# Last stage of a decoder layer: GpSimd adds x to the scaled down product for three of four batches, with VectorE's order shifted around it

## The chip, the cores and the metric

One core of one Trainium2 chip runs the whole layer in one launch. The metric is device microseconds of that core, lower is better; kernels are compared by the median of their runs.

## The reference

Input x is (4, 512, 128) in float32, the context (4, 77, 128). Three blocks follow each other, each added to its input and then layer-normalised: causal self attention with 16 heads, cross attention with 8 heads, and a feed-forward block whose activations and weights are fake-quantised to 8 bits. Only the end of the last one matters here:

```python
h = _act_fake_quant(jax.nn.silu(gate) * up, clip_down[0])       # one scale over all of h
return jnp.einsum('bsi,hi->bsh', h, _weight_fake_quant(w_down)) # 352 -> 128
...
x = _layernorm(x + _L0_ffn_ref(x, ...), axis=-1)
```

The scale of h needs the maximum of |h| over all four batches, so nothing of this last stage starts before the stage ahead of it has ended for all of them.

## The kernel before

Each engine has its own program, and engines meet at semaphores. Tokens lie on the 128 partitions; a batch is T = 4 tiles of 128 tokens, 512 columns of float32 in X. In the last stage, B = 4 batches go through these steps (batch number b from 0):

- ScalarE, `h_steps` (L632): h times the inverse scale plus a constant that rounds it, 128x1536, into one of two buffers; `hround`. From batch 2 on it waits for `hq_ready` of the batch two before.
- VectorE, `h_quant` (L1032, L1034): subtracts the constant and clamps on both sides, to bf16; `hq_ready`.
- TensorE (L1322): 12 products of the quantised h with w_down into one of two PSUM banks; `down_psum`. From batch 2 on it waits until the bank's last reader is done.
- VectorE, `last_norm`: the product L1040 of the bank with a row of scales, into a buffer `y` (one of two, in the tile PT); the sum L1042 of `y` into X; then the statistics: four bn_stats (L681), four bn_aggr (L675) and eps added (L677); `var3_ready`.
- GpSimd (L488): rstd of the batch, (var + eps) to the power -0.5, 128x4; `rstd3_ready`.
- VectorE, `last_shift` (L1053): -mean times rstd, 128x4; `shift3_ready`.
- ScalarE (L644): four writes of X times rstd plus shift, in place; `y_ready`.
- SP (L386): one store of the batch.

All orders are written out by hand. VectorE: h_quant(0), h_quant(1), then for each b last_norm(b), h_quant(b + 2), last_shift(b). ScalarE: h_steps(0), h_steps(1), then for each b h_steps(b + 2) and the four writes of b behind `shift3_ready`; so h_steps(3) stands behind the writes of batch 0. GpSimd has only the four rstd steps. Each engine takes its instructions in this order; one that waits holds up all behind it.

Of the kernel before, what the change touches and what calls it, by code (L numbers as in the profile page):

```python
# [9 lines left out]
ALU = mybir.AluOpType  # L10
AX = mybir.AxisListType

P = 128
# [13 lines left out]
def decoder_kernel(nc, x, ctx_in, w_qkv, q_scale, k_scale, w_out, wq, wk, wv, wo, bo,  # L27
                   clip_x, clip_down, w_gate, w_up, w_down, out):
    B, S, D = x.shape
    M = ctx_in.shape[1]  # L30
    T = S // P
# [24 lines left out]
    with es:  # L56
        def sb(name, shape, dt=F32):
            return es.enter_context(nc.sbuf_tensor(name, shape, dt))

        def sem(name):  # L60
            return es.enter_context(nc.semaphore(name))


        X = sb("X", [P, NT, D])
# [76 lines left out]
        out_row = sb("out_row", [P, D])  # L141
# [12 lines left out]
        silu = PT_flat[:, 0:2 * S].rearrange("p (a n) -> p a n", a=2)  # L154
# [8 lines left out]
        banks = es.enter_context(nc.psum_tensor("banks", [P, 3, 512], F32))  # L163
# [53 lines left out]
        gu_psum, silu_ready, h_ready = sem("gu_psum"), sem("silu_ready"), sem("h_ready")  # L217
        hscale_ready, hround, hq_ready = sem("hscale_ready"), sem("hround"), sem("hq_ready")
        down_psum = sem("down_psum")
        res3_ready, var3_ready, rstd3_ready, shift3_ready, y_ready, stored = (  # L220
            sem("res3_ready"), sem("var3_ready"), sem("rstd3_ready"), sem("shift3_ready"), sem("y_ready"),
            sem("stored"))
        round_ready = sem("round_ready")

        PREP = 26
        FPREP = 3
# [14 lines left out]
        def order():  # L241
# [39 lines left out]
            for n in range(FPREP):  # L281
                at += [(40.3 + 4 * n, "fw_quant", n), (43.3 + 4 * n, "fwT", n)]
            return [(kind, n) for _, kind, n in sorted(at)]

        ORDER = order()
# [104 lines left out]
        def _(pool):  # L390
# [26 lines left out]
            for kind, n in ORDER:  # L417
# [18 lines left out]
                elif kind == "qkv":  # L436
                    b, t = divmod(n, T)
# [43 lines left out]
                    x_steps(3)  # L481
            for b in range(B):

                mv3, rstd3 = ((mv1, rstd1), (mv2, rstd2))[b % 2]
                pool.wait_ge(var3_ready, b + 1)
                if b >= 2:
                    pool.wait_ge(y_ready, b - 1)
                pool.tensor_tensor(rstd3[:, :], mv3[:, :, 1], neg_half[:, 0:T], ALU.pow).then_inc(rstd3_ready, 1)  # L488
# [160 lines left out]
        def _(dve):  # L649
            v = nc.vector  # L650
            steps = 0

            def after(ins):

                nonlocal steps
                steps += 1
                ins.then_inc(dve_step, 1)
                dve.wait_ge(dve_step, steps)

            def tiles(b):  # L660
                return X[:, b * T:(b + 1) * T, :]
# [17 lines left out]
            def variance(stat, mv, views, eps):  # L679
                for j, view in enumerate(views):  # L680
                    last = v.bn_stats(stat[:, j, :], view)  # L681
                after(last)
                return moments(stat, mv, len(views), eps)
# [6 lines left out]
            def x_views(b):  # L690
                return [X[:, b * T + t, :] for t in range(T)]
# [337 lines left out]
            def h_quant(b):  # L1029
                hq = HQ[:, :, b * S:(b + 1) * S].rearrange("p c (a n) -> p a c n", a=2)  # L1030
                dve.wait_ge(hround, b + 1)
                after(v.tensor_scalar(hq, hq_f[:, b % 2, :, :].rearrange("p c (a n) -> p a c n", a=2), ROUND, QMAX,  # L1032
                                      ALU.subtract, ALU.min))
                v.tensor_scalar(hq, hq, -QMAX - 1.0, None, ALU.max).then_inc(hq_ready, 1)  # L1034

            def last_norm(b):
                mv, stat, rstd = ((mv1, stat1, rstd1), (mv2, stat2, rstd2))[b % 2]
                dve.wait_ge(down_psum, b + 1)
                y = silu[:, b % 2, :].rearrange("p (t d) -> p t d", t=T)
                after(v.tensor_tensor(y, banks[:, b % 2, :].rearrange("p (t d) -> p t d", t=T),  # L1040
                                      out_row[:, :].unsqueeze(1).broadcast_to([P, T, D]), ALU.mult))
                v.tensor_tensor(tiles(b), tiles(b), y, ALU.add).then_inc(res3_ready, 1)  # L1042
                dve.wait_ge(res3_ready, b + 1)
                if b >= 2:
                    dve.wait_ge(shift3_ready, b - 1)
                variance(stat, mv, x_views(b), LN_EPS).then_inc(var3_ready, 1)

            def last_shift(b):
                mv, rstd = ((mv1, rstd1), (mv2, rstd2))[b % 2]
                dve.wait_ge(rstd3_ready, b + 1)  # L1050
                if b >= 2:
                    dve.wait_ge(y_ready, b - 1)
                v.scalar_tensor_tensor(shift3[:, b % 2, :], mv[:, 0:T, 0], -1.0, rstd[:, 0:T], ALU.mult,  # L1053
                                       ALU.mult).then_inc(shift3_ready, 1)

            h_quant(0)
            h_quant(1)
            for b in range(B):
                last_norm(b)
                if b + 2 < B:  # L1060
                    h_quant(b + 2)
                last_shift(b)

        @block.tensor
        def _(pe):
# [133 lines left out]
            for kind, n in ORDER:  # L1199
# [16 lines left out]
                elif kind == "qkv":  # L1216
                    b, t = divmod(n, T)
# [4 lines left out]
                elif kind == "turn":  # L1222
                    b, j = divmod(n, HP)
# [28 lines left out]
                elif kind == "cross":  # L1252
                    tile, a = divmod(n, 2)
                    b, t = divmod(tile, T)
# [12 lines left out]
                elif kind == "cross_out":  # L1267
                    b = n // T
# [46 lines left out]
            for b in range(B):  # L1315
                pe.wait_ge(hq_ready, b + 1)
                if b >= 2:
                    pe.wait_ge(res3_ready, b - 1)
                for t in range(T):
                    for c in range(IC):  # L1320
                        r = IROWS[c]
                        last = pe.matmul(banks[:, b % 2, t * D:(t + 1) * D],  # L1322
                                         HQ[0:r, c, b * S + t * P:b * S + (t + 1) * P], wdT[0:r, c, :],
                                         start=(c == 0), stop=(c == IC - 1))
                last.then_inc(down_psum, 1)
# [24 lines left out]
```

## Time and profile before

| | us |
|---|---|
| median of 3 runs | 316.49 |
| lowest, highest | 315.68, 321.51 |
| the profiled execution, whole time | 315.63 |
| its span, first to last instruction | 313.9 |
| VectorE busy in the span | 191.2 (61%) |
| GpSimd busy in the span | 105.5 (34%) |

The profile is of one execution. Times in its rows are microseconds from the start of the span; durations with the word ns or above 100 in a row of a group are nanoseconds. PE is TensorE, PEld its weight load, DVE VectorE, ACT ScalarE, POOL GpSimd, SP the queue of the stores. A row of the timeline gives start, duration, engine, line, operation, what it writes and reads, and, in brackets, how long the engine was idle before and what ended this. Several instructions of a line in a row are merged (x4).

### The profile page before, as it was taken

To read this page: it belongs to the slowest core of one execution; us is meant where nothing else is said; L and a number is where in the kernel's file an instruction comes from. 1 tells how busy PE (TensorE), PEld (TensorE's weight loads), DVE (VectorE), ACT (ScalarE), POOL (GpSimd) and SP (SyncE) were. 2 spreads that over 40 slices of the span, in tenths; PEclk is the share of its full clock that TensorE was granted. 3 is DMA by queue.
4 is the path that set the end of the run, shared out by engine and by line. 5 is a ranking of instruction groups with operands and counts; after the bars stand their busy time and mean duration, and the time that the engine had idled before them with its cause. 6 is when DMAs were issued, how large, how long until landed. Compare 5 with 4: busy or idle time off the path is not lost.

```text
span 313.9 us, 4642 instructions
## 1 busy us (share of the span) xinstructions
PE 211.9 (68%) x1528; PEld 118.1 (38%) x1529; DVE 191.2 (61%) x566; ACT 168.4 (54%) x268; POOL 105.5 (34%) x172
## 2 busy tenths in 40 slices
PE   1687977768749988974989777987636823631510
PEld 0355752123322546342355443545324622211410
DVE  0488679202598996579864356552547644785972
ACT  1174667477845568663676666764101402774343
POOL 6130244131660254256143424453111413421221
PEclk9999997699985999978799979998857975895555
DMA  4700143993007700000850000000000000000022
GB/s 132 205 0 3 40 118 87 149 199 74 1 2 135 132 3 2 0 4 0 160 110 0 3 2 0 0 2 0 3 1 0 0 0 0 0 2 0 1 67 67
DMA packets 37460, 13.38 MB, mean 43 GB/s; under 512 B 25859, under 2 KB 37051, under 8 KB 37435
## 3 DMA queue, kind: packets, MB, share of 16 engines
q1 hardware_dynamic: 36680, 12.51, 18.3%
q10 hardware_dynamic: 755, 0.55, 0.7%
q8 instruction: 14, 0.23, 0.3%
q14 instruction: 11, 0.09, 0.1%
HBM read 4.45 MB, written 2.31 MB: 22 GB/s over the span
## 4 chain that ended last, share of the span: by engine, by line
PE 33%; DVE 27%; issue 10%; ACT 8%; POOL 6%; POOLq 0%; ACTq 0%; DVEq 0%
PE avb L1142 7%; PE banks L1274 5%; PE banks L1087 5%; PE banks L1256 4%; PE ring L1131 4%; DVE X L687 3%; DVE stat L681 2%; PE banks L1220 2%; ACT PT L510 2%; DVE smax L885 2%; PE ring L1309 1%; DVE qkn L696 1%; DVE mv L675 1%; POOL rstd L488 1%; DVE ssum L959 1%
## 5 line engine op out<-in xcount | busy, mean ns | idle before, releaser
L510 ACT ACTIVATE PT<-ring 128x1024 f32<-128x1024 f32 x64 | 64.9, 1021 | 35.6 <-PE ring L1131 35.4
L425 POOL TENSOR_SCALAR_AFFINE_SELECT PT<-PT 128x256 f32<-128x256 f32 (+1 forms) x96 | 46.4, 516 | 16.1 <-ACT PT L513 16.1
L1142 PE MATMUL avb<-PT,v_aug 128*32 128x128 f32 (+3 forms) x512 | 44.9, 472 | 2.2 <-POOL PT L425 2.2
L1131 PE MATMUL ring<-QK 51*128 51x384 bf16 (+3 forms) x256 | 37.1, 329 | 4.2 <-ACT PT L510 3.6
L457 POOL TENSOR_TENSOR s<-s,srec 128x616 f32<-128x616 f32 x12 | 14.6, 1217 | 54.1 <-DVE srec L961 54.1
L1131 PEld LDWEIGHTS ring<-QK 51*128 51x128 bf16 x256 | 10.8, 96 | 35.5 <-issue 20.2
L1142 PEld LDWEIGHTS avb<-PT,v_aug 128*32 128x32 f32 x512 | 14.0, 114 | 21.5 <-issue 15.6
L1087 PE MATMUL banks<-ident,X 128*128 128x128 f32 x32 | 7.0, 357 | 22.2 <-DVE X L687 15.0
L1256 PE MATMUL banks<-A,late 128*128 128x308 f32 x52 | 20.4, 508 | 0.0
L513 ACT ACTIVATE PT<-ring 128x512 f32<-128x512 f32 x32 | 19.1, 597 | 1.6 <-PE ring L1131 1.6
L1274 PE MATMUL banks<-VO,late 128*128 128x128 f32 (+1 forms) x120 | 17.5, 296 | 3.6 <-ACT late L595 3.6
L443 POOL COPY v_aug<-qkv_nat 128x128 f32<-128x128 f32 x16 | 4.5, 296 | 41.8 <-ACT qkv_nat L526 27.0
L1220 PE MATMUL banks<-w_qkv_sb,xT 128*128 128x384 f32 x32 | 16.2, 611 | 3.4 <-DVE xT L908 2.6
L669 DVE BATCH_NORM_STATS2 stat<-qkv_nat 128x6 f32<-128x128 f32 x32 | 7.8, 285 | 16.7 <-ACT qkv_nat L526 16.6
L1274 PEld LDWEIGHTS banks<-VO,late 128*128 128x128 f32 (+1 forms) x120 | 15.3, 202 | 5.6 <-ACT late L595 5.6
L566 ACT ACTIVATE oT_sb<-avb 128x512 f32<-128x512 f32 x16 | 9.6, 597 | 12.3 <-PE avb L1142 12.3
L885 DVE TENSOR_REDUCE smax<-banks 128x4 f32<-128x308 f32 x26 | 12.2, 470 | 5.9 <-PE banks L1256 5.9
L959 DVE TENSOR_REDUCE ssum<-s 128x8 f32<-128x616 f32 x12 | 9.5, 791 | 10.1 <-ACT s L581 10.1
L687 DVE TENSOR_SCALAR X<-X,mv,rstd 128x128 f32<-128x128 f32 x32 | 12.0, 444 | 5.7 <-POOL rstd L461 3.4
L526 ACT ACTIVATE qkv_nat<-banks 128x384 f32<-128x384 f32 x16 | 7.9, 492 | 13.0 <-PE banks L1220 12.8
L810 DVE RECIPROCAL rden<-banks 128x16 f32<-128x16 f32 x16 | 3.9, 245 | 15.7 <-PE banks L1087 15.7
L1256 PEld LDWEIGHTS banks<-A,late 128*128 128x128 f32 x52 | 9.6, 212 | 10.4 <-issue 8.8
(181 smaller groups left out, 436.3 us busy)
## 6 DMA issues: line engine op xcount, KB each, us to landing
X<-in_x_dram SPq DMA_DIRECT2D x4, 256.0 KB, 7.4
VO<-vo_d SPq DMA_DIRECT2D x4, 256.0 KB
out_dram<-X SPq DMA_DIRECT2D x4, 256.0 KB, 2.3
vo_d<-late SPq DMA_DIRECT2D x2, 308.0 KB
vo_d<-s SPq DMA_DIRECT2D x2, 308.0 KB
QK<-NS SPq DMA_TRANSPOSE x24, 3.4
wk_sb<-in_L_xattn_Wk_dram SPq DMA_DIRECT2D x1, 256.0 KB, 7.9
wv_sb<-in_L_xattn_Wv_dram SPq DMA_DIRECT2D x1, 256.0 KB, 8.9
```

What stands on the lines that cost most here:

```text
L425: last = pool.affine_select(out=v, in_=v, pattern=[[0, v.shape[1]], [1, P]], compare_op=ALU.is_ge, fill=0.0, base=0, channel_multiplier=-1)
L457: pool.tensor_tensor(pr, pr, srec[:, :].unsqueeze(2).broadcast_to([P, CH, M]), ALU.mult).then_inc(p2_ready, 1)
L510: nc.scalar.activation(PT[:, s % NPT, 1024 * r:1024 * r + w], ring[:, n % 2, 0:w], ACT.Exp).then_inc(probs_ready, 1)
L513: nc.scalar.activation(PT[:, s % NPT, 2048:2560].rearrange("p (a n) -> p a n", a=2), ring[:, n % 2, :].rearrange("p (a n) -> p a n", a=2)[ ...
L687: last = v.tensor_scalar(view, view, mv[:, j, 0:1], rstd[:, j:j + 1], ALU.subtract, ALU.mult)
L885: after(v.tensor_reduce(smax[:, a, :], sc, AX.X, ALU.max))
L1087: last = pe.transpose(to[:, t * P:(t + 1) * P], view, ident[:, :])
L1131: last = pe.matmul(ring[:, n % 2, 512 * a + col:512 * a + col + S - kt * P], QK[at, b % 2, 1, j, kt * P:(kt + 1) * P], QK[at, b % 2, 0, j, ...
L1142: last = pe.matmul(avb[32 * j:32 * j + 32, kt * P:S], v_aug[:, b % 2, kt, h * VW:h * VW + 32], PT[:, (2 * u + j // 2) % NPT, col:col + S - ...
L1220: pe.matmul(take("qkv", n)[:, 0:3 * D], xT[:, t * P:(t + 1) * P], w_qkv_sb[:, :], start=True, stop=True).then_inc(qkv_psum, 1)
L1256: pe.matmul(take("cross", n)[:, 0:CM // 2], x1T[:, t * P:(t + 1) * P], A[:, b, a * (CM // 2):(a + 1) * (CM // 2)], start=True, stop=True). ...
L1274: last = pe.matmul(work[:, 0:D], p2T_of(n)[0:r, c, :], VO[0:r, b, c, :], start=(c == 0), stop=(c == CHUNKS - 1))
```

## The change

For batches 0 to 2 the sum of X and `y` moves from VectorE (L1042) to GpSimd, ahead of the rstd step of the same batch in GpSimd's order; for batch 3 it stays on VectorE. `last_norm` is split: `last_product` makes `y`, `last_stats` makes the statistics and waits for the sum, wherever it was made. VectorE's order becomes h_quant(0), h_quant(1), last_product(0), h_quant(2), and then for each b: last_stats(b), last_product(b + 1), last_shift(b), h_quant(b + 3). TensorE's wait for its bank is on the product (`y_scaled`) instead of the sum (`res3_ready`). The programs of ScalarE and SP are the same.

```diff
@@ gpsimd
             for b in range(B):
 
+                if b + 1 < B:
+                    pool.wait_ge(y_scaled, b + 1)
+                    pool.tensor_tensor(X[:, b * T:(b + 1) * T, :], X[:, b * T:(b + 1) * T, :],
+                                       silu[:, b % 2, :].rearrange("p (t d) -> p t d", t=T), ALU.add).then_inc(y_added, 1)
                 mv3, rstd3 = ((mv1, rstd1), (mv2, rstd2))[b % 2]
                 pool.wait_ge(var3_ready, b + 1)
@@ vector
-            def last_norm(b):
+            def last_product(b):
+
+                dve.wait_ge(down_psum, b + 1)
+                if 2 <= b < B - 1:
+                    dve.wait_ge(y_added, b - 1)
+                y = silu[:, b % 2, :].rearrange("p (t d) -> p t d", t=T)
+                v.tensor_tensor(y, banks[:, b % 2, :].rearrange("p (t d) -> p t d", t=T),
+                                out_row[:, :].unsqueeze(1).broadcast_to([P, T, D]), ALU.mult).then_inc(y_scaled, 1)
+                dve.wait_ge(y_scaled, b + 1)
+                if b == B - 1:
+                    v.tensor_tensor(tiles(b), tiles(b), y, ALU.add).then_inc(last_added, 1)
+
+            def last_stats(b):
                 mv, stat, rstd = ((mv1, stat1, rstd1), (mv2, stat2, rstd2))[b % 2]
-                dve.wait_ge(down_psum, b + 1)
-                y = silu[:, b % 2, :].rearrange("p (t d) -> p t d", t=T)
-                after(v.tensor_tensor(y, banks[:, b % 2, :].rearrange("p (t d) -> p t d", t=T),
-                                      out_row[:, :].unsqueeze(1).broadcast_to([P, T, D]), ALU.mult))
-                v.tensor_tensor(tiles(b), tiles(b), y, ALU.add).then_inc(res3_ready, 1)
-                dve.wait_ge(res3_ready, b + 1)
+                if b == B - 1:
+                    dve.wait_ge(last_added, 1)
+                else:
+                    dve.wait_ge(y_added, b + 1)
                 if b >= 2:
                     dve.wait_ge(shift3_ready, b - 1)
                 variance(stat, mv, x_views(b), LN_EPS).then_inc(var3_ready, 1)
@@
             h_quant(0)
             h_quant(1)
+            last_product(0)
+            h_quant(2)
             for b in range(B):
-                last_norm(b)
-                if b + 2 < B:
-                    h_quant(b + 2)
+                last_stats(b)
+                if b + 1 < B:
+                    last_product(b + 1)
                 last_shift(b)
+                if b + 3 < B:
+                    h_quant(b + 3)
@@ tensor
                 if b >= 2:
-                    pe.wait_ge(res3_ready, b - 1)
+                    pe.wait_ge(y_scaled, b - 1)
```

## Rows read from the trace of the kernel before

**Rows 1.** Busy time of each engine in a stretch of the last stage.
```profile
core 0: us, PE busy (x) PEld busy (x) DVE busy (x) ACT busy (x) POOL busy (x), PEclk, DMA share, GB/s
291.40:309.50 18.10, 4.36 (x36) 3.57 (x36) 14.46 (x52) 6.66 (x15) 5.02 (x4) 0.50 0.15 44
```

**Rows 2.** Waits from 284 us on: us in total, times, longest.
```profile
DVE shift L1053 <- POOL rstd L488: 2.6, 3, 1.1
DVE NS L1032 <- ACT PT L632: 1.9, 2, 1.5
```

**Rows 3.** Timeline of VectorE, 291 to 309.6 us.
```profile
291.40 0.69 DVE L1040 TENSOR_TENSOR PT<-banks,out_row 128x512 f32<-128x512 f32 x1
292.12 0.69 DVE L1042 TENSOR_TENSOR X<-X,PT 128x512 f32<-128x512 f32 x1
292.85 0.87 DVE L681 BATCH_NORM_STATS2 stat<-X 128x6 f32<-128x128 f32 x4
...
294.17 0.17 DVE L677 TENSOR_SCALAR mv<-mv 128x4 f32<-128x4 f32 x1
294.25 0.95 DVE L1032 TENSOR_SCALAR NS<-PT 128x1536 bf16<-128x1536 f32 x1
295.24 0.56 DVE L1034 TENSOR_SCALAR NS<-NS 128x1536 bf16<-128x1536 bf16 x1
296.11 0.16 DVE L1053 SCALAR_TENSOR_TENSOR shift<-mv,rstd 128x4 f32<-128x4 f32 x1 [0.31 <-POOL rstd L488]
...
299.55 0.96 DVE L1032 TENSOR_SCALAR NS<-PT 128x1536 bf16<-128x1536 f32 x1 [0.42 <-ACT PT L632]
300.54 0.56 DVE L1034 TENSOR_SCALAR NS<-NS 128x1536 bf16<-128x1536 bf16 x1
...
308.00 0.17 DVE L677 TENSOR_SCALAR mv<-mv 128x4 f32<-128x4 f32 x1
```

**Rows 4.** Timeline of ScalarE, 284 to 310 us.
```profile
286.51 5.03 ACT L632 ACTIVATE PT<-QK,round_col,xscale 128x1536 f32<-128x1536 f32 x3 [4.29 <-DVE xscale L988]
296.31 1.65 ACT L644 ACTIVATE X<-X,shift,rstd 128x128 f32<-128x128 f32 x4 [4.76 <-DVE shift L1053]
297.86 1.66 ACT L632 ACTIVATE PT<-QK,round_col,xscale 128x1536 f32<-128x1536 f32 x1
```

**Rows 5.** Groups of GpSimd over the span: busy us, mean ns, idle before.
```profile
L457 POOL TENSOR_TENSOR s<-s,srec 128x616 f32<-128x616 f32 x12 | 14.6, 1217 | 54.1 <-DVE srec L961 54.1
...
L478 POOL TENSOR_TENSOR QK<-PT 96x512 f32<-96x512 f32 x4 | 5.1, 1265 | 12.2 <-ACT PT L622 12.2
```

**Rows 6.** Instructions of L465: shortest, median and longest in ns.
```profile
L465 POOL TENSOR_SCALAR PT<-X,xscale x3: 692/747/895, 261.8 to 271.7; 128x512 f32<-128x512 f32 x3
```

**Rows 7.** Timeline of all engines, 83.86 to 84.0 us.
```profile
82.27 1.65 POOL L434 TENSOR_TENSOR rstd<-mv,neg_half 128x8 f32<-128x8 f32 x1 [0.88 <-DVE mv L677]
...
83.87 0.64 POOL L425 TENSOR_SCALAR_AFFINE_SELECT PT<-PT 128x512 f32<-128x512 f32 x1
...
83.94 0.70 DVE L696 SCALAR_TENSOR_TENSOR qkn<-qkv_nat,rstd,scale_row 128x128 f32<-128x128 f32 x1 [1.77 <-POOL rstd L434]
```

**Rows 8.** Timeline of VectorE, 16.8 to 16.9 us.
```profile
16.71 0.34 DVE L696 SCALAR_TENSOR_TENSOR qkn<-qkv_nat,rstd,scale_row 128x128 f32<-128x128 f32 x1
```

**Rows 9.** Timeline of all engines, 261.6 to 263.6 us.
```profile
261.65 0.49 DVE L1000 TENSOR_SCALAR PT<-X,xscale 128x512 f32<-128x512 f32 x1
261.80 0.90 POOL L465 TENSOR_SCALAR PT<-X,xscale 128x512 f32<-128x512 f32 x1 [4.86 <-DVE gscale L996]
262.17 0.80 DVE L1001 TENSOR_SCALAR PT<-PT 128x512 f32<-128x512 f32 x1
```

**Rows 10.** Timeline of all engines, 18.3 to 20 us.
```profile
18.57 0.43 DVE L713 CAST NS<-qkn 128x512 bf16<-128x512 f32 x1
...
18.72 1.15 POOL L434 TENSOR_TENSOR rstd<-mv,neg_half 128x4 f32<-128x4 f32 x1 [0.86 <-DVE mv L677]
19.04 0.69 DVE L714 TENSOR_TENSOR resid<-qkn,NS 128x512 f32<-128x512 f32 x1
```

**Rows 11.** Timeline of GpSimd, 291 to 309.6 us.
```profile
294.42 1.66 POOL L488 TENSOR_TENSOR rstd<-mv,neg_half 128x4 f32<-128x4 f32 x1 [10.86 <-DVE mv L677]
...
308.24 1.01 POOL L488 TENSOR_TENSOR rstd<-mv,neg_half 128x4 f32<-128x4 f32 x1 [3.13 <-DVE mv L677]
```

More of the change, by code:

```diff
@@ L219, in decoder_kernel @@
         down_psum = sem("down_psum")
-        res3_ready, var3_ready, rstd3_ready, shift3_ready, y_ready, stored = (
-            sem("res3_ready"), sem("var3_ready"), sem("rstd3_ready"), sem("shift3_ready"), sem("y_ready"),
+        var3_ready, rstd3_ready, shift3_ready, y_ready, stored = (
+            sem("var3_ready"), sem("rstd3_ready"), sem("shift3_ready"), sem("y_ready"),
             sem("stored"))
         round_ready = sem("round_ready")
+        y_scaled, y_added, last_added = sem("y_scaled"), sem("y_added"), sem("last_added")
         PREP = 26
```

## The prediction

> **What bounds the kernel now.** Read the last stage alone; the diff touches nothing ahead of it. The stretch sums come first: from the first product of this stage to the last shift, 18.1 us, VectorE is busy for 14.46 us, ScalarE for 6.66, GpSimd for 5.02, TensorE for 4.36 [rows 1]. So VectorE is the engine to relieve, but it also idles for some 3.6 us. The waits say where: 2.6 us behind GpSimd's rstd (the shift waits) and, of the two waits of the quantise step on ScalarE, one inside the stretch [rows 2]. Then VectorE in order of time [rows 3]: product L1040, sum L1042, statistics L681 to L677, quantise L1032 and L1034, shift L1053, then the next batch. I number batches 0 to 3. The reader is to see two things there. First, the quantise step of batch 2 (0.95 + 0.56 us) runs while GpSimd makes rstd of batch 0, so that idle time is already filled. Second, the quantise step of batch 3 waits: it starts at 299.55, when ScalarE's rounding L632 ends, and this rounding stands behind ScalarE's four writes L644 of batch 0, which wait for shift(0) [rows 3, 4]. So there is a chain: shift(0), L644, L632, quantise(3). From the end of shift(0) at 296.27 to the end of quantise(3) at 301.10 it takes 4.83 us, and VectorE can't shorten it.
>
> **What the change does to VectorE's load.** Three sums (L1042, 0.69 us and a gap of 0.03 each, 2.16 us in all) leave VectorE [rows 3]. Three adds of 128x512 appear on GpSimd. That add is not in the trace. Nearest is L478, a two-input multiply of 96x512: 1.265 us. A two-input multiply of 128x616, where one input repeats a column, took 1.217 [rows 5]. From below, the one-input step L465 of 128x512 took 0.692 at best [rows 6]; from above, if the time went with partitions, 1.265 x 128/96 = 1.69. I take 1.26, as L478 has the same columns and two full inputs. None is below nothing: the sum has to be made somewhere, and statistics wait for it.
>
> The Trainium skill (GPSIMD Engine Reference, Performance versus the Vector engine) measures such an add at 1.96 times VectorE's time. As an estimate from that page, 0.69 x 1.96 is 1.35 us, which would make the sum below some 0.3 us longer; L478 speaks for 1.26.
>
> **Do the two engines run beside each other?** In this trace often not. After a GpSimd rstd step ended at 83.92, GpSimd went straight on with L425 (83.87, 0.64 us), and VectorE's L696, released by that same rstd, took 0.70 us; the same instruction elsewhere took 0.34 [rows 7, 8]. It ends 0.13 us behind L425: it stood until GpSimd was done. Likewise around 262: L465 on GpSimd took 0.90 instead of 0.692 and ended at 262.70, and VectorE's L1001, begun at 262.17 in the gap behind L1000, ended 0.27 us later [rows 6, 9]. So they take turns by whole instructions, and GpSimd's waiting one goes first when VectorE's ends. There are exceptions: rstd steps of 4 columns. L714, a sum with two SBUF inputs, took 0.69 inside such a step, no more than L1042 alone [rows 3, 10].
>
> The Trainium skill (SBUF — State Buffer, Who interferes with whom) states this as an exclusive lock on a port pair that VectorE and GpSimd share, held for the whole instruction, by fast VectorE modes and by VectorE instructions with two SBUF inputs. L425 against L696 agrees, 0.70 for 0.34 us [rows 7, 8]; the rstd step against L714 does not [rows 10]. By the rule taken to the letter, the sum of batch 3 would wait for the rstd of batch 2 as well, some 0.5 us more.
>
> **The new order, step by step.** Until 292.09 (end of product(0)) nothing changes.
>
> Quantise(2) now follows product(0) directly; its input is ready, since the third rounding ended at 286.51 + 5.03 = 291.54 [rows 4]. L1032 starts at 292.12 and ends at 293.08. GpSimd's add(0) is released at 292.17 (0.08 behind VectorE, as rstd behind L677) and stands behind L1032; then it runs to about 293.08 + 1.26 - 0.13 = 294.21 (L465 too saved some 0.13 of its start while it waited). L1034 stands behind it and needs some 0.4 more: 294.63. Had L1034 gone first, the sum would be 0.2 us more. Only now statistics(0) start: 294.55 to 296.04, at 1.49 us a block (292.85 to 294.34) [rows 3]; an instruction with no wait starts some 0.08 before the last one's recorded end, as L1032 does behind L677. Before, they ended at 294.34. So the cover for add(0) is quantise(2), but the two don't overlap, they add up: 1.7 us later.
>
> Product(1) goes beside rstd(0): it reads PSUM and one SBUF row, and TensorE made its input long before. Rstd(0) no longer collides with a quantise step and takes 1.01 instead of 1.66 [rows 11]: 296.11 to 297.12. Next on GpSimd's queue is add(1), free to go, since product(1) ended at 296.65. Shift(0) on VectorE, two SBUF inputs, is released by the same rstd: the very situation of L425 and L696. I expect shift(0) to stand until add(1) ends, 297.08 + 1.26 = 298.34, and to end at 298.42; before 296.27. This is +2.15.
>
> Behind shift(0) hangs the chain of 4.83 us: quantise(3) ends at 303.25. The new order puts it ahead of statistics(1), product(2) and shift(1) in VectorE's queue. Before, statistics(1) ran while ScalarE was at it. Add(1) is thus covered completely, but VectorE has nothing to do for some 3 us. TensorE's products don't matter, nor does its new wait, on the product instead of the sum: down(2) gets its input at 294.6, down(3) at 303.3, and both are wanted 5 us later or more. The wait of product(2) for add(0) is long met.
>
> From there: statistics(1) to 304.66; rstd(1) 304.74 to 305.75, with product(2) beside it; add(2) stands behind rstd(1) on GpSimd, although product(2) is done by 305.3, and ends at 306.97; statistics(2) 307.00 to 308.49; product(3) and its sum on VectorE, 1.33 more, to 309.82, with rstd(2) beside them; shift(2) to 309.90; statistics(3) to 311.31. Before, from 301.10 to 308.17 it was 7.07 us; now 8.06, which is +1.0: the two moved waits (rstd(1), then add(2)) are on the path in full, and the two sums saved there don't pay for them. After statistics(3) all is as before: rstd, shift, four writes, one store. The store of batch 2 comes some 3 us ahead of the last, as now, so SP's queue isn't in the way.
>
> **Sum.** +2.15 + 1.0 = +3.15 us on a span of 313.9 and a time of 315.63: 318.8. The median of the runs shown, 316.49, stands 0.86 above this execution; with it, 319.6. I say 319.2, between them.
>
> **Rivals.**
> - No taking of turns at all: add(0) runs beside quantise(2) (292.17 to 293.43), statistics(0) start 1.0 us earlier, and shift(0) doesn't wait for add(1), another 1.1. Then +1.05: 316.7 to 317.5. Against it stand the turns that L1001 and L696 took [rows 7 to 9].
> - Only shift(0) escapes, because it has 4 columns (L714 beside the rstd step is the argument for small things passing): +2.0, 317.6 to 318.5.
> - The add costs with partitions, 1.69: three adds on the path, 3 x 0.43, +4.4: 320.0 to 320.9.
> - Slower by over 2% (over 6.3 us): the only free price is the add's. All three are on the path, so it needs 1.06 more on each: 2.3 us, 4.5 ns a column, where the trace has at most 2.5 (L478). From there it decides.
> - It is faster, by the load: 2.16 us less on VectorE, 313.5 to 314.3. This needs each add to be hidden and quantise(3) not to be waited for. Add(2) has only a shift of 0.16 for cover, and L632 still stands behind L644, so I see no way.
>
> **How the numbers follow.** The forecast, both collisions: 0.62. Only shift(0) escapes 0.13, no turns 0.08, 1.69 us adds 0.10, over 2% slower 0.04, faster by the load 0.02, and 0.01 for a gain of over 2% that I don't see. Range 316.8 to 321.2: from no turns to the dearer add with the median's spread; it leaves some 0.15 out. A measurement of this kernel tells about 2% from no change, 310.2 to 322.8 here. All named cases but the dearest add lie inside it, so: faster 0.01, within 0.95, slower 0.04.
>
> **What would show it.** In the profile after: add(0) of about 2 us or more in the record, as its wait counts into it, or a long L1034; shift L1053 of batch 0 at over 1 us instead of 0.16; quantise(3) starting at about 301.7 with VectorE idle for some 3 us ahead of it, ended by ScalarE's L632; rstd(0) back at 1.01; GpSimd's adds at 1.26 where nothing stands in the way; the last statistics ending near 311.3. The prediction is wrong if shift(0) keeps 0.16 us, or if the add of GpSimd is far from 1.26, or if ScalarE's rounding of batch 3 comes before its writes of batch 0.

## The result, and the profile after

| | before | changed |
|---|---|---|
| median of 37 runs each, us | 318.31 | 322.43 |
| lowest | 315.44 | 317.76 |
| ratio, undisturbed runs alone | 1 | 1.0089 (1.0059 to 1.0119) |
| last stage in the profile, us | 24.62 | 27.75 |

The change makes the kernel 0.9% slower: on the 316.49 us of the prediction that is 319.3. The medians lie further apart because more of the changed kernel's runs were disturbed (over 1.5% above the fastest: 18 of 37 against 12), and its profiled execution is such a one: all that comes ahead of the last stage took 6.59 us longer in it (the stage begins at 293.10 instead of 286.51), though the change doesn't touch it. So I compare the stage by itself, from the start of the first rounding to the end of the last write, both in ScalarE's timeline, and count times of after from the stage's start. By that it is +3.13 us.

The stretch sums from the first product to the start of the last shift, and the waits from 290 us on (total, times, longest):

```profile
297.99:319.02 21.03, 4.37 (x36) 3.57 (x36) 14.99 (x49) 6.64 (x14) 8.57 (x7) 0.50 0.08 25
```
```profile
DVE NS L1037 <- ACT PT L637: 4.8, 2, 3.3
DVE shift L1068 <- POOL rstd L493: 2.3, 3, 1.1
```

VectorE lost three sums, but its busy time went up, from 14.46 us [rows 1] to 14.99, or 15.14 with the last shift, which rows 1 takes in: instructions that stand behind GpSimd count as busy. Its wait for ScalarE's rounding grew from 1.9 to 4.8 us, its wait for rstd hardly changed [rows 2]. Now VectorE in order of time. The new line numbers: product L1047, quantise L1037 and L1039, statistics L686 to L682, shift L1068, sum of batch 3 L1051.

```profile
297.99 0.69 DVE L1047 TENSOR_TENSOR PT<-banks,out_row 128x512 f32<-128x512 f32 x1
298.71 0.96 DVE L1037 TENSOR_SCALAR NS<-PT 128x1536 bf16<-128x1536 f32 x1
299.71 1.50 DVE L1039 TENSOR_SCALAR NS<-NS 128x1536 bf16<-128x1536 bf16 x1
301.13 0.86 DVE L686 BATCH_NORM_STATS2 stat<-X 128x6 f32<-128x128 f32 x4
...
303.81 1.14 DVE L1068 SCALAR_TENSOR_TENSOR shift<-mv,rstd 128x4 f32<-128x4 f32 x1 [0.61 <-POOL rstd L493]
308.23 0.96 DVE L1037 TENSOR_SCALAR NS<-PT 128x1536 bf16<-128x1536 f32 x1 [3.27 <-ACT PT L637]
309.22 0.56 DVE L1039 TENSOR_SCALAR NS<-NS 128x1536 bf16<-128x1536 bf16 x1
309.70 0.87 DVE L686 BATCH_NORM_STATS2 stat<-X 128x6 f32<-128x128 f32 x4
...
312.39 1.15 DVE L1068 SCALAR_TENSOR_TENSOR shift<-mv,rstd 128x4 f32<-128x4 f32 x1 [0.61 <-POOL rstd L493]
313.55 0.87 DVE L686 BATCH_NORM_STATS2 stat<-X 128x6 f32<-128x128 f32 x4
...
315.67 0.69 DVE L1051 TENSOR_TENSOR X<-X,PT 128x512 f32<-128x512 f32 x1
...
317.72 0.17 DVE L682 TENSOR_SCALAR mv<-mv 128x4 f32<-128x4 f32 x1
```

GpSimd's timeline (add L487, rstd L493) and ScalarE's (writes L649, roundings L637):

```profile
298.76 2.03 POOL L487 TENSOR_TENSOR X<-X,PT 128x512 f32<-128x512 f32 x1 [8.60 <-DVE PT L1047]
302.69 1.02 POOL L493 TENSOR_TENSOR rstd<-mv,neg_half 128x4 f32<-128x4 f32 x1 [1.90 <-DVE mv L682]
303.68 1.26 POOL L487 TENSOR_TENSOR X<-X,PT 128x512 f32<-128x512 f32 x1
311.26 1.02 POOL L493 TENSOR_TENSOR rstd<-mv,neg_half 128x4 f32<-128x4 f32 x1 [6.32 <-DVE mv L682]
312.26 1.26 POOL L487 TENSOR_TENSOR X<-X,PT 128x512 f32<-128x512 f32 x1
315.12 1.02 POOL L493 TENSOR_TENSOR rstd<-mv,neg_half 128x4 f32<-128x4 f32 x1 [1.60 <-DVE mv L682]
```
```profile
293.10 5.03 ACT L637 ACTIVATE PT<-QK,round_col,xscale 128x1536 f32<-128x1536 f32 x3 [4.28 <-DVE xscale L993]
304.99 1.65 ACT L649 ACTIVATE X<-X,shift,rstd 128x128 f32<-128x128 f32 x4 [6.86 <-DVE shift L1068]
306.54 1.65 ACT L637 ACTIVATE PT<-QK,round_col,xscale 128x1536 f32<-128x1536 f32 x1
```

The reader is to see three things. An add that meets nothing takes 1.26 us; the first takes 2.03, because it stands until L1037 ends at 299.67, and then L1039 stands until the add is done: 1.50 for 0.56 us [rows 3]. The shifts of batches 0 and 1, released by an rstd with an add right behind it on GpSimd, take 1.14 and 1.15 us for 0.16, and end with the add. And shift(0), L649, L637, quantise(3) follow each other without a gap, while VectorE idles 3.27 us at the head of its queue.

### The profile page after: what moved, and what is told of

It reads as the page before. It is cut to its first block, busy times and chain, and to the rows that moved or that the text cites. A ratio compares the mean times of both kernels' runs of the same rounds, so it can differ in the third digit from the quotient of the medians.

```text
span 323.6 us, 4646 instructions
## 1 busy us (share of the span) xinstructions
PE 216.8 (67%) x1528; PEld 118.8 (37%) x1529; DVE 192.0 (59%) x563; ACT 168.9 (52%) x268; POOL 109.9 (34%) x175
## 3 DMA queue, kind: packets, MB, share of 16 engines
HBM read 4.45 MB, written 2.31 MB: 21 GB/s over the span
## 4 chain that ended last, share of the span: by engine, by line
PE 36%; DVE 28%; ACT 9%; issue 7%; POOL 4%; POOLq 0%; ACTq 0%; DVEq 0%
PE avb L1161 8%; PE banks L1293 5%; PE banks L1106 5%; PE ring L1150 4%; PE banks L1275 4%; DVE X L692 3%; DVE stat L686 2%; PE banks L1239 2%; PE ring L1275 2%; DVE mv L680 1%; PE ring L1328 1%; DVE QK L1021 1%; DVE qkn L701 1%; DVE ssum L964 1%; DVE smax L890 1%
## 5 line engine op out<-in xcount | busy, mean ns | idle before, releaser
L426 POOL TENSOR_SCALAR_AFFINE_SELECT PT<-PT 128x256 f32<-128x256 f32 (+1 forms) x96 | 47.3, 526 | 19.6 <-ACT PT L518 19.6
L1161 PE MATMUL avb<-PT,v_aug 128*32 128x128 f32 (+3 forms) x512 | 46.8, 490 | 2.3 <-POOL PT L426 2.3
L1275 PE MATMUL banks<-A,late 128*128 128x308 f32 x52 | 22.0, 541 | 1.1 <-DVE o_nat L818 1.1
L1161 PEld LDWEIGHTS avb<-PT,v_aug 128*32 128x32 f32 x512 | 14.3, 117 | 21.9 <-issue 16.6
L1239 PE MATMUL banks<-w_qkv_sb,xT 128*128 128x384 f32 x32 | 17.1, 642 | 3.6 <-DVE xT L913 2.8
L1341 PE MATMUL banks<-wdT,NS 128*128 128x128 bf16 (+1 forms) x48 | 5.8, 311 | 12.6 <-DVE NS L1039 12.6
```

The source lines that it names most:

```text
L426: last = pool.affine_select(out=v, in_=v, pattern=[[0, v.shape[1]], [1, P]], compare_op=ALU.is_ge, fill=0.0, base=0, channel_multiplier=-1)
L1161: last = pe.matmul(avb[32 * j:32 * j + 32, kt * P:S], v_aug[:, b % 2, kt, h * VW:h * VW + 32], PT[:, (2 * u + j // 2) % NPT, col:col + S - ...
L1239: pe.matmul(take("qkv", n)[:, 0:3 * D], xT[:, t * P:(t + 1) * P], w_qkv_sb[:, :], start=True, stop=True).then_inc(qkv_psum, 1)
L1275: pe.matmul(take("cross", n)[:, 0:CM // 2], x1T[:, t * P:(t + 1) * P], A[:, b, a * (CM // 2):(a + 1) * (CM // 2)], start=True, stop=True). ...
```

## The experiments

All stage times are from the first rounding to the end of the last write. Ratios are to the kernel before, in runs on the same chip. Each stage time is of one profiled execution. Outside the stage the executions differ by several us (the stage began anywhere from 286.5 to 295.3 us in these profiles), so the ratios scatter more than the stage does; where their intervals overlap, I go by the stage.

| run | stage, us | expected | ratio to before |
|---|---|---|---|
| before | 24.62 | | 1 |
| changed | 27.75 | | 1.0089 (1.0059 to 1.0119) |
| shift ahead of the add | 27.21 | 26.9 | 1.0116 (1.0086 to 1.0146) |
| early rounding | 24.38 | 24.3 | 0.9980 (0.9943 to 1.0017) |
| order alone | 25.44 | 25.4 | 1.0016 (0.9984 to 1.0048) |
| adds alone | 26.57 | 25.5 | 1.0135 (1.0078 to 1.0192) |
| order, sums on VectorE, early rounding | 22.07 | 21.9 | 0.9886 (0.9812 to 0.9961) |
| before with early rounding | 24.48 | 24.5 | 0.9947 (0.9900 to 0.9994) |
| shift with one tensor input | 27.95 | 27.1 | 1.0113 (1.0056 to 1.0171) |
| adds placed apart from two-input instructions | 22.00 | 21.7 | 0.9858 (0.9777 to 0.9938) |

**Order alone.** The changed kernel without GpSimd's adds; each sum follows its product on VectorE.

```diff
-                if b + 1 < B:
-                    pool.wait_ge(y_scaled, b + 1)
-                    pool.tensor_tensor(X[:, b * T:(b + 1) * T, :], ...).then_inc(y_added, 1)
...
-                if b == B - 1:
-                    v.tensor_tensor(tiles(b), tiles(b), y, ALU.add).then_inc(last_added, 1)
+                v.tensor_tensor(tiles(b), tiles(b), y, ALU.add).then_inc(y_added, 1)
```

> VectorE's new order alone: the sums of all batches are made on VectorE right behind the product, GpSimd has no add. Theory: no collision with an add, so the shift of batch 0 is on time, yet quantise of batch 3 still waits ahead of the statistics of batch 1; stage about 25.4 us, 0.8 us over before. Rival (the queue's order is the whole loss): 27.5 us, as after. Rival (GpSimd's add is the whole loss): 24.6 us or less, as before.

It took 25.44 us: 0.82 of the 3.13 us belong to the order, 2.31 to the adds in it. VectorE's timeline:

```profile
298.95 0.86 DVE L682 BATCH_NORM_STATS2 stat<-X 128x6 f32<-128x128 f32 x4
...
301.68 0.15 DVE L1058 SCALAR_TENSOR_TENSOR shift<-mv,rstd 128x4 f32<-128x4 f32 x1
305.10 0.96 DVE L1033 TENSOR_SCALAR NS<-PT 128x1536 bf16<-128x1536 f32 x1 [3.27 <-ACT PT L633]
...
309.41 0.87 DVE L682 BATCH_NORM_STATS2 stat<-X 128x6 f32<-128x128 f32 x4
```

The shift is back at 0.15 us, but the wait of 3.27 us for ScalarE is the same to the hundredth: it is the length of ScalarE's four writes and its rounding behind a shift, whenever that comes. Counted from the stage's start (291.27 here), statistics(0) begin at 7.68 (changed: 8.03), quantise(3) at 13.83 (15.13), statistics(2) at 18.14 (20.45). So of the 2.31 us of the adds, 0.35 go at add(0) beside quantise(2), 0.95 up to quantise(3), where the shift stood, and 1.01 at add(2), which stands on the path.

**Adds alone.** GpSimd's adds in VectorE's old order.

```diff
-            last_product(0)
-            h_quant(2)
             for b in range(B):
+                last_product(b)
                 last_stats(b)
-                if b + 1 < B:
-                    last_product(b + 1)
+                if b + 2 < B:
+                    h_quant(b + 2)
                 last_shift(b)
-                if b + 3 < B:
-                    h_quant(b + 3)
```

> GpSimd's three adds alone, in VectorE's old order: product, statistics, quantise, shift for each batch. VectorE waits for each add, 1.26 us for 0.69 on VectorE and two handovers, with nothing beside it; no quantise step is near an add. Theory: three times some 0.6 us on the path, less what quantise of batch 3 waited for ScalarE (0.4 us); stage about 25.5 us. Rival (GpSimd's add is the whole loss): 27.7 us. Rival (the order is the whole loss): 24.6 us.

It took 26.57, so I missed by 1.07. From product to statistics, in VectorE's timeline, and two rows of GpSimd's, add(0) and rstd(1):

```profile
296.46 0.69 DVE L1047 TENSOR_TENSOR PT<-banks,out_row 128x512 f32<-128x512 f32 x1
298.60 0.87 DVE L686 BATCH_NORM_STATS2 stat<-X 128x6 f32<-128x128 f32 x4 [1.44 <-POOL X L487]
```
```profile
297.24 1.26 POOL L487 TENSOR_TENSOR X<-X,PT 128x512 f32<-128x512 f32 x1 [8.61 <-DVE PT L1047]
...
305.64 1.66 POOL L493 TENSOR_TENSOR rstd<-mv,neg_half 128x4 f32<-128x4 f32 x1 [1.67 <-DVE mv L682]
```

That is 2.14 us for the 1.45 of before (291.40 to 292.85) [rows 3]; with batches 1 and 2 it is 2.05 us more in all, where I had put 1.8. Of the 0.4 us of waiting for ScalarE that I subtracted, only 0.12 comes back: quantise(3) starts at once, so it stands beside the whole of rstd(1), which took 1.66 us here as rstd(0) did before [rows 11], and the shift waits for that. The other half of the miss is a slip: the terms of the expectation make 24.62 + 1.8 - 0.4 = 26.0, not 25.5. In this order the adds have nothing beside them and no neighbour to collide with, and still lose: a sum that someone waits for is some 0.68 us dearer on GpSimd, two handovers included.

**Shift ahead of the add.**

```diff
                     pool.wait_ge(y_scaled, b + 1)
+                    if b >= 1:
+                        pool.wait_ge(shift3_ready, b)
```

> The changed kernel, except that GpSimd's adds of batches 1 and 2 also wait until VectorE's shift of the batch before is done. The last stage (from the first rounding on ScalarE to the end of the last write) took 24.63 us before and 27.75 us after the change. Theory (the engines take turns, so the shift of batch 0 stood 1.1 us behind an add): the shift is back at 0.16 us, everything behind it comes 1.1 us earlier, the add of batch 2 starts some 0.2 us later; stage about 26.9 us. Rival (the shift is long for some other reason, such as rstd arriving late): the shift stays long or the stage stays at 27.7 us. Rival (only the place of the quantise step in VectorE's queue counts): stage unchanged.

VectorE's and GpSimd's timelines:

```profile
297.48 0.16 DVE L1070 SCALAR_TENSOR_TENSOR shift<-mv,rstd 128x4 f32<-128x4 f32 x1 [0.61 <-POOL rstd L495]
```
```profile
297.79 1.26 POOL L489 TENSOR_TENSOR X<-X,PT 128x512 f32<-128x512 f32 x1 [0.42 <-DVE shift L1070]
...
305.38 1.26 POOL L489 TENSOR_TENSOR X<-X,PT 128x512 f32<-128x512 f32 x1 [0.41 <-DVE shift L1070]
```

The shift takes 0.16 us again, so it was the add that held it. Counted from the stage's start, the end of the shift came 0.98 us earlier (10.87 for 11.85). The stage gave back only 0.54 us of that: the same wait lets add(2), which is on the path, start 0.41 us later, twice what I had put in.

**Shift with one tensor input.**

```diff
-                v.scalar_tensor_tensor(shift3[:, b % 2, :], mv[:, 0:T, 0], -1.0, rstd[:, 0:T], ALU.mult,
-                                       ALU.mult).then_inc(shift3_ready, 1)
+                for t in range(T):
+                    last = v.tensor_scalar(shift3[:, b % 2, t:t + 1], mv[:, t, 0:1], rstd[:, t:t + 1], -1.0, ALU.mult,
+                                           ALU.mult)
+                last.then_inc(shift3_ready, 1)
```

> The changed kernel, but each shift is made by four instructions of one tensor input of one column each, with rstd as a per-partition scalar, instead of one instruction with two tensor inputs of four columns. Theory (an instruction of VectorE with two SBUF tensor inputs stands behind an add of GpSimd, one with a single input doesn't): shift(0) takes some 0.5 us in all instead of 1.14, beside the add; quantise(3) starts 0.6 us earlier; stage about 27.1 us. Rival (any instruction of VectorE that reads SBUF stands behind the add): shift(0) takes 1.14 us and more, stage 28.0 us.

VectorE's and GpSimd's timelines:

```profile
300.72 0.58 DVE L1069 TENSOR_SCALAR shift<-mv,rstd 128x1 f32<-128x1 f32 x4 [0.61 <-POOL rstd L493]
```
```profile
300.59 1.26 POOL L487 TENSOR_TENSOR X<-X,PT 128x512 f32<-128x512 f32 x1
```

Four instructions with one tensor input pass beside the add: done at 301.30, the add at 301.85. The one with two tensor inputs had to wait for its end. So reading these two tensors beside an add is not what holds the shift. The four differ from the one in width (1 column for 4) and operation too. Width is not it: in the run with the adds placed apart, below, product(2), which is much wider (128x512) and has one of its two inputs in PSUM, took its usual 0.69 us inside GpSimd's adds. That leaves two inputs in SBUF, or the operation SCALAR_TENSOR_TENSOR itself, which no run tells apart. The stage is 27.95, not 27.1: I had not priced the shifts of batches 2 and 3, which nothing held and which now cost 0.57 instead of 0.16 us each on the path.

**Early rounding.** ScalarE's rounding of batch 3 ahead of its writes of batch 0; both collisions stay.

```diff
-            h_steps(0)
-            h_steps(1)
             for b in range(B):
-
-                if b + 2 < B:
-                    h_steps(b + 2)
+                h_steps(b)
+            for b in range(B):
```

> The changed kernel, except that ScalarE makes the rounding of batch 3 ahead of its writes of batch 0; both collisions stay. Theory (quantise of batch 3 waits at the head of VectorE's queue for ScalarE, which waits for the late shift): that wait of over 3 us goes, stage about 24.3 us, some 3.5 us less than after and about as before. Rival (the loss is GpSimd's slow add and its collisions, which cost their time whatever ScalarE does): at most some 0.5 us gained, stage 27.2 us or more.

VectorE's timeline:

```profile
298.11 1.14 DVE L1066 SCALAR_TENSOR_TENSOR shift<-mv,rstd 128x4 f32<-128x4 f32 x1 [0.61 <-POOL rstd L493]
299.18 0.95 DVE L1035 TENSOR_SCALAR NS<-PT 128x1536 bf16<-128x1536 f32 x1
```

The shift still takes 1.14 us, and quantise(3) follows it without a wait. The stage is 3.37 us shorter with the collisions untouched. With order alone, above, and the run that has both edits, below, this makes a square of four runs, all in the new order:

| stage, us | late rounding | early rounding | difference |
|---|---|---|---|
| adds on GpSimd | 27.75 | 24.38 | 3.37 |
| sums on VectorE | 25.44 | 22.07 | 3.37 |
| difference | 2.31 | 2.31 | |

The adds with their collisions cost 2.31 us with the wait or without it, and the wait costs 3.37 with the adds or without: the two add up, and neither needs the other. The order without both is 2.55 under before, and 3.37 + 2.31 - 2.55 is the +3.13. The rival of this run was right that the adds cost their time whatever ScalarE does; but it missed that the wait was a second loss beside them.

**Before with early rounding**, the same edit in the kernel before.

> The kernel before, with ScalarE's rounding of batch 3 ahead of its writes of batch 0 and nothing else. Theory: VectorE waited 0.42 us for it, but quantise(3), begun earlier, then stands fully beside rstd(1), which goes from 1.34 to 1.66 us, and the shift waits for that: stage about 24.5 us against 24.62. Rival (early rounding is a gain by itself, in any order): 24.0 us or less, which would make it the cause of the gain in the other run.

GpSimd's timeline:

```profile
308.00 1.65 POOL L488 TENSOR_TENSOR rstd<-mv,neg_half 128x4 f32<-128x4 f32 x1 [3.13 <-DVE mv L675]
```

24.48 us: by itself the edit gives the stage 0.14 us, as rstd(1) takes 1.65 us beside quantise(3). The ratio lies lower than that accounts for; as nothing outside the stage differs, I don't read more into it.

**Order, sums on VectorE, early rounding**, the edits of the order-alone and early-rounding runs together.

> VectorE's new order with all sums on VectorE (as in the order-alone run), and ScalarE's rounding of batch 3 ahead of its writes of batch 0. Theory (the order itself is good: products and sums cover the rstd steps; what spoiled it was the wait of quantise(3) for ScalarE): 3.3 us of VectorE's idle time go, of the stage's 25.44 us in the order-alone run about 21.9 are left, 2.7 us under before, ratio about 0.991. Rival (the early rounding only moves the wait, as its gain in the changed kernel was collisions given back): 24.3 us or more.

VectorE's timeline, and the stretch sums from the first product to a moment after the last shift has started:

```profile
297.52 0.16 DVE L1056 SCALAR_TENSOR_TENSOR shift<-mv,rstd 128x4 f32<-128x4 f32 x1
297.60 0.95 DVE L1031 TENSOR_SCALAR NS<-PT 128x1536 bf16<-128x1536 f32 x1
```
```profile
292.01:307.40 15.39, 4.37 (x36) 3.57 (x36) 13.79 (x52) 6.64 (x14) 4.04 (x4) 0.50 0.12 35
```

22.07 us, 2.55 under before, and faster in the whole (0.9886, 0.9812 to 0.9961). VectorE is busy for 13.79 of 15.39 us (13.90 of 15.50 to the end of the shift); before it was 14.46 of 18.10 [rows 1]. Each of the first three rstd steps now has the next product and sum beside it, and none stands beside a quantise step. This version beats both kernels.

**Adds placed apart.** Early rounding, and an order in which the adds meet no quantise step and no shift.

```diff
+            for b in range(B - 1):
+                pool.wait_ge(y_scaled, b + 1)
+                pool.tensor_tensor(X[:, b * T:(b + 1) * T, :], ...).then_inc(y_added, 1)
             for b in range(B):
...
+            for b in range(B):
+                h_quant(b)
+            for b in range(3):
+                last_product(b)
+            last_stats(0)
+            last_product(3)
+            last_stats(1)
+            last_shift(0)
+            last_stats(2)
+            last_shift(1)
+            last_stats(3)
+            last_shift(2)
+            last_shift(3)
```

> GpSimd's three adds again, placed where VectorE has only instructions with one SBUF input: all four quantise steps first, then the products of batches 0 to 2, statistics(0), the product and sum of batch 3, statistics(1), shift(0), statistics(2), shift(1), statistics(3), shift(2), shift(3); GpSimd makes all adds ahead of its rstd steps, and ScalarE all roundings ahead of its writes. Theory: no quantise step beside an add, each add 1.26 us; but product(2) waits for the buffer that add(0) reads and product(3) for add(1), and ScalarE's four writes come close together; stage about 21.7 us, no more than 0.3 under the same with sums on VectorE. Rival (with the collisions gone the adds give back their 2.2 us of VectorE): 20.0 us or less. Rival (GpSimd's adds are a loss anywhere): over 22.5 us.

VectorE's, GpSimd's and ScalarE's timelines:

```profile
296.99 0.69 DVE L1045 TENSOR_TENSOR PT<-banks,out_row 128x512 f32<-128x512 f32 x1 [0.95 <-PE banks L1341]
```
```profile
295.39 3.71 POOL L485 TENSOR_TENSOR X<-X,PT 128x512 f32<-128x512 f32 x3 [11.81 <-DVE PT L1045]
```
```profile
302.04 6.50 ACT L647 ACTIVATE X<-X,shift,rstd 128x128 f32<-128x128 f32 x16 [8.91 <-DVE shift L1066]
```

Three adds in 3.71 us: no collision, and VectorE has 2.2 us less to do. The stage is 22.00 against 22.07 with the sums on VectorE, which is no gain. The order that keeps the adds apart makes VectorE wait elsewhere: 0.95 us for TensorE, whose bank is free only after product(0), put behind all four quantise steps. And from shift(0) to the end of the stage ScalarE's sixteen writes follow each other without a gap, 6.50 us, so nothing that VectorE saves behind shift(0) can show. No run has this order with the sums on VectorE; what the adds alone are worth in it is not shown.

## Why the prediction was right

- **Add(0) beside quantise(2)**: forecast that they add up, the add done at 294.21 and L1034 at 294.63. Measured, less the 6.59 us: 294.20 and 294.62. GpSimd's waiting instruction did go first in the gap between L1037 and L1039.
- **Shift(0) behind add(1)**: forecast end 298.42, measured 298.36. That it was the add, the run with the shift ahead shows; that an instruction with one tensor input passes where this one stood, the run with such shifts.
- **Chain of 4.83 us to the end of quantise(3)**: forecast end 303.25, measured 303.19 (309.78). The wait in it costs 3.37 us, as the early rounding shows. It is not what makes the collisions a loss, though: with or without it the adds cost 2.31 us.
- **Add(2) on the path**: forecast +1.0 from there to the end of the last statistics, 8.06 us; they ended at 311.30 (317.89), forecast 311.31.
- **The sum**: +3.15 forecast, +3.13 in the profile, and 1.0089 of the 316.49 is 319.3 for 319.2 forecast. That the whole time is met to 0.1 us is luck: its interval goes from 318.4 to 320.3, and the base of the forecast was put halfway between two values. The stage is where the forecast is tested.
- **The sum of batch 3 beside rstd(2)**: forecast not to wait. L1051, two SBUF inputs, began at 315.67, inside the rstd step of 315.12 to 316.14, and took 0.69 us as alone. By the port rule of the Trainium skill (SBUF — State Buffer, Who interferes with whom), taken to the letter, it would have waited; for adds against quantise steps and shifts the trace agrees with the rule.
- **The price of an add**: 1.26 us, as L478 said, and the case of 1.69 us falls. The estimate from the Trainium skill (GPSIMD Engine Reference, Performance versus the Vector engine), 1.35 us by a ratio measured at 2048 columns, was 0.09 too long.

Of the rivals, no turns (+1.05) and only the shift escaping (+2.0) fall by the rows of L1039 and L1068. The load argument was half right: VectorE's 2.16 us can be taken off, but in the one order without a collision that was run the stage came out no shorter than with the sums on VectorE.

What was less right came in the experiments, where I priced three edits too kindly: the shift's wait also delays add(2), four small shifts replace one on the path too, and a quantise step that starts earlier stretches rstd again (in that expectation the sum was wrong as well).

## What to carry to other kernels

Before moving an elementwise step from VectorE to GpSimd, look which VectorE instructions will stand beside it: here the quantise steps and a shift with two SBUF inputs took turns with the add, the shift though it has only 4 columns. Ask what waits behind the held instruction; here a shift of 0.16 us held ScalarE's writes, a rounding, and with it the head of VectorE's queue. But test the wait and the offload apart, each without the other: here they were two losses, 3.37 and 2.31 us, that only added up. And try the new order without the offload: here order and one ScalarE step moved gave 2.55 us of the stage, and the offload, placed where it met no collision, nothing on top.

## What the runs showed of the hardware

A shift of 128x4 stood 1.14 us behind a GpSimd add of 1.26, and four instructions of one tensor input each, reading the same two tensors, took 0.58 us in all beside such an add. In the same way a product of 128x512 with one input in PSUM took its usual 0.69 us inside the adds. GpSimd's add that waited for a quantise step went ahead of VectorE's next instruction, though the gap between the two was 0.04 us: L1039 took 1.50 us for 0.56.
